# A decoder layer on one core: another table for the order in which five engines interleave seven stages

## The chip, the cores and the metric

The kernel runs on one core of one Trainium2 chip. The metric is the device time of one execution in microseconds (us), lower is better. The engines are TensorE (PE in the profile; PEld is its weight load), VectorE (DVE), ScalarE (ACT), GpSimd (POOL) and SyncE (SP), each with its own instruction queue, which it works off strictly in order.

## The reference, cut to what matters

One layer over 8 sequences of 256 tokens with 256 channels, all in float32: a gated delta-rule attention with a multi-scale convolution, a deformable cross attention (5 sampled positions, 16 heads) and a mixture of 8 experts, each followed by a residual sum and a layer norm.

```python
q, k, v = short_conv_silu(x @ Wq), short_conv_silu(x @ Wk), short_conv_silu(x @ Wv)
delta_out = delta_rule_chunkwise(q, k, v, beta)          # needs (I + A)^-1 of each chunk
ms_out = multiscale_conv(v, ms_w3, ms_w15, ms_w31, ...)  # depthwise taps 3, 15, 31
o = w0 * ms_out + w1 * delta_out + w2 * v                # w = softmax of a small network
x = layernorm(x + rmsnorm(o) @ Wo)
sk, sv = samples of K, V at 5 fractional positions of each head and query
x = layernorm(x + softmax(q . sk) @ sv @ Wo + bo)
x = layernorm(x + moe_top2(x))                           # routed by softmax(x @ w_router)
```

## The kernel before

The first phase takes one sequence (batch) per body, with its work cut into stages that are generators. The stages are: F (projections of k, v, q, their convolution and activation), A1 and A2 (the inverse of the chunk matrix and the delta rule, for two chunks of 128 tokens in one go; its steps are named gram, gramT, P2, P2T, P4, T2T, T8T, T8, W, WT, W2, U, T32T, T32, Y, YT, Y2, V, TT, aT, u0, S0, u1, o1), T1 and T2 (98 taps of the multi-scale convolution on VectorE, two per step: T1 has 32 steps and T2 has 17), L (mixing, gates, output projection, first norm; logit, fuse, gate, rms, oT, attn and norm are steps of it), B (cross attention's projections, tables, and for four of the five sampled positions k the steps gather, dist and hats for two halves) and R (the fifth position, softmax, context, output projection, second norm, router and slots). The second phase runs the 8 experts, the third the last norm.

Up to seven stages of up to four batches are interleaved: a full body runs A2 and T2 and L of batch i+1, B of batch i, R of batch i-1, and F, A1 and T1 of batch i+2. All four compute engines run the same interleaving: `ORDER` (line 105) is one list of stage names, `order` (line 114) gives each name the next step of that stage, and `run` (line 121) lets each engine issue its own part of each step (an engine that has nothing in a step passes it by). So a step's place in the table sets its place in four queues at once; what an engine finds unfinished there, it waits for by semaphore, and everything behind it waits too. SyncE is not ordered by the table. There are two partial bodies (57 to 164 us and 164 to 283 us of the profiled execution: without B and R, then without R), five full ones (283 to 930 us: one written out, four in a loop, lines 994, 1742, 1925), one of A2, T2, L, B and R (930 to 1030 us), then B and R alone, and from about 1140 us the experts.

Names that the steps below touch: a bank ring (line 133) is one or two PSUM banks used in turn, where TensorE may not fill a bank before its reader has read it. VectorE's `evict` (line 1332) reads a bank of the inverse and adds to it: steps T2T, U and V write tile Tb, steps T8T, T32T and TT write Ta, aT writes Tn. Taps (line 1319) read two tiles of SBUF, vpad and acc. The scores of sample k on VectorE (line 1633) need GpSimd's product k (line 1841), which needs ScalarE's copies of the gathered samples (tile gs); score 0, 1 and 2 stand in the steps gather10, gather20 and gather30 of B, score 3 in hats31, score 4 in R's step last. GpSimd also stores the routed rows by four indirect DMAs per body (line 1879, R's step slots), computes the inverse norms rinv (line 1775, A1's step sums), vb and kb (k_chan), the squares of k and q (line 1781), four masked copies XT (lines 1812, 1815, A1's step gramT), the residual x_bo (line 1852, gather30) and the square of the gated output (line 1826, L's step gate). VectorE's copy kn (line 1372, step k_tok) needs rinv. TensorE's step xout multiplies by cT, and VectorE adds the residual to it (line 1554).

Of the kernel before, what the change touches and what calls it, by code (L numbers as in the profile page):

```python
# [23 lines left out]
B, T, D = 8, 256, 256  # L24
# [59 lines left out]
for j in range(B):  # L84
# [7 lines left out]
    A2=INVERSE[HEAD:] + ["u0", "S0", "u1", "o1"],  # L92
    L=["mix", "ms", "statT", "hid", "logit", "fuse", "gate", "rms", "oT", "attn", "norm"],
    A1=["sums", "k_tok", "k_chan"] + INVERSE[:HEAD],
    B=(["x1T", "Qc", "off", "tables", "Qt", "first0", "first1"]
       + [f"{part}{k}{half}" for k in range(NK - 1) for half in range(2)
          for part in ("gather", "dist", "hats")]),
    R=["gather0", "gather1", "turn", "last", "max", "exp", "ctx", "ctxT", "xout", "norm", "x2T", "route",
       "top", "pos", "slots"],
    F=[name + part for name in "kvq" for part in ("", "_conv", "_act")],  # L100
# [2 lines left out]
TAPS_HERE, TAPS_NEXT = [2] * 17, [2] * 32  # L103
SEGMENTS["T2"], SEGMENTS["T1"] = list(range(len(TAPS_HERE))), list(range(len(TAPS_NEXT)))
ORDER = (
# [5 lines left out]
).split()  # L111


# [1899 lines left out]
```

## Time and profile before

| what | value |
|---|---|
| median of 3 runs | 1484.42 us (1482.53 to 1485.69) |
| the profiled execution's own time | 1486.53 us |
| its span in the profile | 1484.4 us |
| TensorE busy | 1179.6 us, 79% of the span |
| VectorE busy | 1109.9 us, 75% |
| ScalarE busy | 741.5 us, 50% |
| GpSimd busy | 394.5 us, 27% |
| mean granted TensorE clock | 0.902 |

The shares are means over phases with different limits: the batches until about 1140 us, where VectorE is busiest, and the experts, where TensorE is. The span runs from the first to the last recorded instruction; the execution's own time is 2.1 us longer, and it lies 2.1 us above the median of the three runs.

### The profile page before, as it was taken

Reading aid. Unit: us, or ns where it says so; the run is one execution under the profiler, and the core shown is the slowest. Engines: PE = TensorE matmul, PEld = TensorE weight load, DVE = VectorE, ACT = ScalarE, POOL = GpSimd, SP = SyncE. Lnnn points to the kernel's source line nnn. Section 1 sums busy time; section 2 is a strip of 40 time slices with the busy share of each in tenths; the row PEclk is TensorE's granted clock in tenths of the full one; section 3 lists DMA queues with packets and bytes.
Section 4 is the critical chain, followed back from the end, with each engine's and each line's share of the span. In section 5 each row is a group of like instructions: output and inputs, shape, how many; then the busy total and the mean of one; then the engine's idle time right before and its main releaser. Section 6 shows DMA issues by size and latency. Waiting matters only on the chain.

```text
span 1484.4 us, 24638 instructions
## 1 busy us (share of the span) xinstructions
PE 1179.6 (79%) x8575; PEld 1001.1 (67%) x8582; DVE 1109.9 (75%) x2387; ACT 741.5 (50%) x1193; POOL 394.5 (27%) x303
## 2 busy tenths in 40 slices
PE   4787798689689778967976896897573599999991
PEld 3675677577577566756866775674442599999991
DVE  5988868898998979898897889853525367777754
ACT  1233378368566637855663675576591233333320
POOL 4204005114412501431151134122121122222233
PEclk8799899999899889989998998998675699999996
DMA  8100100000000000000000000001100244444424
GB/s 322 51 1 0 30 1 2 24 15 16 14 18 23 1 26 12 15 21 9 15 8 25 13 15 9 15 23 63 62 14 7 63 104 105 104 103 103 104 26 131
DMA packets 37797, 63.58 MB, mean 43 GB/s; under 512 B 8573, under 2 KB 27494, under 8 KB 34762
## 3 DMA queue, kind: packets, MB, share of 16 engines
q1 hardware_dynamic: 28250, 44.75, 9.1%
q0 software_dynamic: 9456, 17.71, 5.5%
q8 instruction: 45, 0.74, 0.2%
q14 instruction: 46, 0.38, 0.1%
HBM read 39.36 MB, written 22.09 MB: 41 GB/s over the span
## 4 chain that ended last, share of the span: by engine, by line
PE 46%; DVE 32%; issue 10%; ACT 8%; DMA 2%; POOL 1%; SPq 1%; DVEq 1%; ACTq 0%; POOLq 0%
PE bank L559 42%; DVE acc L1319 10%; PE bank L562 4%; ACT nhat L1017 2%; ACT nhat L1132 2%; DVE Tb L1332 2%; DVE actx L1548 1%; DVE Ta L1346 1%; DVE y L1279 1%; DVE XT L1344 1%; DVE Ta L1332 1%; ACT gT L1017 1%; DVE late L1429 1%; DVE o L1424 1%; DVE late L1426 1%
## 5 line engine op out<-in xcount | busy, mean ns | idle before, releaser
L1319 DVE SCALAR_TENSOR_TENSOR acc<-vpad,msw,acc 128x256 f32<-128x256 f32 x736 | 340.1, 525 | 13.3 <-issue 7.2
L1017 ACT ACTIVATE nhat<-bank 120x512 f32<-120x512 f32 x320 | 174.3, 601 | 46.2 <-PE bank L559 45.0
L559 PE MATMUL bank<-ixp,sel 97*120 97x256 bf16 x640 | 113.0, 294 | 56.2 <-ACT nhat L1017 47.5
L1132 ACT ACTIVATE nhat<-nhat 120x2048 f32<-120x2048 f32 x80 | 153.7, 1921 | 4.4
L559 PE MATMUL bank<-w_part,hT_part 128*128 128x256 f32 x1152 | 140.0, 283 | 0.0
L559 PE MATMUL bank<-xeT_part,w_part 128*128 128x512 f32 (+1 forms) x768 | 137.7, 341 | 1.5 <-DVE xeT_part L1647 1.5
L559 PEld LDWEIGHTS bank<-w_part,hT_part 128*128 128x128 f32 x1152 | 138.7, 192 | 0.0
L1891 POOL DMA_INDIRECT y_rows<-ye,yrow_i x48 | 77.3, 1611 | 225.0 <-DVE ye L1697 217.3
L559 PEld LDWEIGHTS bank<-xeT_part,w_part 128*128 128x128 f32 x768 | 120.0, 192 | 18.8 <-issue 1.9
L559 PEld LDWEIGHTS bank<-ixp,sel 97*120 97x120 bf16 x640 | 73.5, 140 | 87.7 <-ACT nhat L1017 66.2
L1841 POOL TENSOR_TENSOR prod<-gs,Qs 128x512 f32<-128x512 f32 x40 | 56.1, 1402 | 235.4 <-ACT gs L1017 222.3
L1017 ACT ACTIVATE W<-bank 128x512 f32<-128x512 f32 x144 | 83.1, 598 | 62.3 <-PE bank L559 45.2
L1017 ACT ACTIVATE h<-bank,b 128x512 f32<-128x512 f32 (+1 forms) x128 | 72.1, 581 | 56.3 <-PE bank L559 46.9
L559 PE MATMUL bank<-nhat,tab 120*32 120x256 f32 x1280 | 94.3, 416 | 3.6 <-ACT gs L1017 2.3
L559 PE MATMUL bank<-Tb,W 128*128 128x128 f32 x384 | 62.1, 329 | 21.8 <-DVE Tb L1332 21.7
L559 PEld LDWEIGHTS bank<-Tb,W 128*128 128x128 f32 x384 | 58.6, 241 | 27.2 <-DVE Tb L1332 26.7
L1185 ACT ACTIVATE w_part<-w 128x2048 fp32r<-128x2048 f32 x8 | 15.3, 1918 | 116.1 <-PE bank L559 116.1
L1781 POOL TENSOR_TENSOR th<-qk 128x512 f32<-128x512 f32 x16 | 18.3, 1141 | 174.8 <-DVE qk L1286 174.8
L1639 DVE TENSOR_TENSOR hT_part<-h,hT_part 128x768 fp32r<-128x768 f32 x64 | 61.3, 958 | 2.2
L1691 DVE TENSOR_TENSOR ye<-bank,b 128x512 f32<-128x512 f32 x24 | 16.6, 692 | 61.2 <-PE bank L559 60.6
L559 PEld LDWEIGHTS bank<-nhat,tab 120*32 120x32 f32 x1280 | 35.5, 115 | 36.8 <-issue 16.8
L1017 ACT ACTIVATE gT<-bank 128x512 f32<-128x512 f32 x80 | 48.1, 602 | 23.8 <-PE bank L559 23.7
(262 smaller groups left out, 2552.5 us busy)
## 6 DMA issues: line engine op xcount, KB each, us to landing
w<-in_w SPq DMA_DIRECT2D x16, 1024.0 KB, 9.2
expert_in<-gs POOLq DMA_DIRECT2D x6, 1056.0 KB, 13.4
xe<-expert_in SPq DMA_DIRECT2D x8, 792.0 KB, 6.3
xT<-in_xT SPq DMA_DIRECT2D x8, 256.0 KB, 2.8
xT_fusion<-in_xT SPq DMA_DIRECT2D x8, 256.0 KB, 2.7
x_tok<-in_x_tok SPq DMA_DIRECT2D x8, 256.0 KB, 2.6
y_rows<-x SPq DMA_DIRECT2D x8, 256.0 KB, 2.6
fx<-y_rows SPq DMA_DIRECT2D x8, 256.0 KB, 4.7
```

Of the source, the lines that this page charges most:

```text
L559: return nc.tensor.matmul(o, lhsT, rhs, start=first, stop=last)
L562: return nc.tensor.transpose(o, a, eye if ident is None else ident)
L1017: nc.scalar.activation(dst, view(bank), func, **kw).then_inc(was_read(ring, use), 1)
L1132: act.activation(nhat[half][:, :, :], nhat[half][:, :, :], ACT.Relu, scale=-1.0, bias=1.0).then_inc(sem["nhat"], 1)
L1185: act.activation(w2_p[0][:, :, :], w2_sb[j][:, :, :], ACT.Copy)\
L1319: ins = dve.scalar_tensor_tensor(dst, src, w, dst, ALU.mult, ALU.add)
L1332: dve.tensor_tensor(dst, bank[:, :].rearrange("p (h t) -> p h t", h=H), in1, op)\
L1639: dve.tensor_tensor(parts[1], x, parts[0].bitcast(f32), ALU.subtract)\
L1691: dve.tensor_tensor(ye[j][:, 2 * n:2 * n + 2, :], bank[:, :].rearrange("p (t d) -> p t d", t=2), b2_sb[j][:, :].unsqueeze(1).broadcast_to( ...
L1781: pool.tensor_tensor(sq[:, t, :, :], qk[:, t, :, :], qk[:, t, :, :], ALU.mult)\
L1841: pool.tensor_tensor(prod[k % 2][:, :, :, :], gs[:, :, k % 2, :, :], split(Qs[:, :, :], XH), ALU.mult).then_inc(sem["prod"], 1)
L1891: pool.indirect_dma_start(out=y_dram, out_offset=bass.IndirectOffsetOnAxis(ap=yrow_i[j][:, t:t + 1], axis=0), in_=ye[j][:, t, :], in_offse ...
```

## The change

Only the table `ORDER` is replaced. Each stage keeps its own steps in their own sequence and all instructions stay the same, on the same engines. What changes is how the stages' steps alternate, on four engines at once.

```diff
@@ -103,11 +103,11 @@
 ORDER = (
-    "T2 R B A2 R T2 B B A2 A2 A2 T2 R A2 R B T2 T2 B A2 R R B R F T2 A2 T2 T2 B T2 R B F A2 "
...
+    "R B A2 A2 T2 T2 B B A2 R A2 R R B A2 T2 T2 R T2 T2 B A2 F T2 R B R F A2 T2 A2 A2 B T2 "
...
```

Three places of it, from the body in the loop. The first is GpSimd around the indirect stores. In the rows, `prod` is product 1, `rinv` the inverse norms:

```order
 L1841 TENSOR_TENSOR prod<-gs,Qs 128x512
 L1781 TENSOR_TENSOR th<-qk 128x512
-L1879 DMA expert_in<-x,sslot_i 6144x264 x4
 L1841 TENSOR_TENSOR prod<-gs,Qs 128x512
 L1788 TENSOR_SCALAR sums<-sums 128x16
 L1775 TENSOR_TENSOR rinv<-sums,minus_half 128x16
+L1879 DMA expert_in<-x,sslot_i 6144x264 x4
 L1796 TENSOR_TENSOR vb<-vt,beta 128x512
 L1799 TENSOR_TENSOR kb<-kn,beta 128x256
```

The four stores stood ahead of product 1 and of rinv, and now stand behind both. On VectorE one pair of taps more stands between the sums and kn.

The second is GpSimd somewhat later, from the gates (`o<-v_gate,wts`) to the residual; here `prod` is product 2:

```order
 L1821 TENSOR_TENSOR o<-v_gate,wts 128x512
-L1841 TENSOR_TENSOR prod<-gs,Qs 128x512
+L1826 TENSOR_TENSOR o<-late 128x512
 L1812 TENSOR_TENSOR XT_0<-XT_0,masks 128x512
 L1815 TENSOR_TENSOR XT_0<-XT_0,masks 128x512
 L1812 TENSOR_TENSOR XT_1<-XT_1,masks 128x512
 L1815 TENSOR_TENSOR XT_1<-XT_1,masks 128x512
+L1841 TENSOR_TENSOR prod<-gs,Qs 128x512
 L1852 TENSOR_TENSOR x_bo<-x,xb 128x512
-L1826 TENSOR_TENSOR o<-late 128x512
 L1775 TENSOR_TENSOR rrms<-rms,minus_half 128x8
```

Product 2 stood ahead of the four XT copies and now stands behind them; VectorE's score 2 still follows its own part of the step gramT with one pair of taps between.

The third is TensorE from step V (`Ta,W`) to step aT (`qk,kz`); `masks,actx` is ctxT, `xwT,cT` xout, `xT,wqkv` the projection of v, `Tb,W` TT, `ixp,sel` distances, `nhat,tab` a gather. Before:

```order
L559 MATMUL bank<-xT,wqkv 128x256 x4
...
L559 MATMUL bank<-Ta,W_0 128x128 x4
L559 MATMUL bank<-Ta,W_1 128x128 x4
...
L559 MATMUL bank<-ixp,sel 120x256 x4
...
L559 MATMUL bank<-nhat,tab 32x256 x8
...
L559 MATMUL bank<-Tb,W_0 128x128 x4
L559 MATMUL bank<-Tb,W_1 128x128 x4
```

and now:

```order
L559 MATMUL bank<-Ta,W_0 128x128 x4
L559 MATMUL bank<-Ta,W_1 128x128 x4
...
L562 MATMUL bank<-masks,actx 128x128 x4
...
L559 MATMUL bank<-nhat,tab 32x256 x8
...
L559 MATMUL bank<-xwT,cT 128x256 x4
...
L559 MATMUL bank<-ixp,sel 120x256 x4
...
L559 MATMUL bank<-xT,wqkv 128x256 x4
...
L559 MATMUL bank<-ixp,sel 120x256 x4
...
L559 MATMUL bank<-Tb,W_0 128x128 x4
L559 MATMUL bank<-Tb,W_1 128x128 x4
```

Step V came forward past ctxT, the first gather, xout and the projection of v, which now stand between V and TT. On VectorE V is now followed by one pair of taps, then by the eviction of xout, the activation of k and TT; the convolution of v, which stood between V and TT, comes after aT. Further moves on VectorE, all of the same kind: the tables (line 1505) and score 4 stand ahead of the eviction of T32T instead of behind it; three pairs of taps stand between the softmax's maximum and its exponential's readers; the convolution of k follows the context (line 1548) directly; o1 stands ahead of the activation of q; the step gate stands ahead of gramT; and T8T stands behind the step attn with seven pairs of taps between oT and attn.

## Rows read from the trace of the kernel before

**Rows 1.** Busy time by stretch: columns are stretch, its us, busy PE, PEld, DVE, ACT, POOL.

```profile
536.00:667.00 131.00, 105.50 (x828) 88.54 (x816) 113.03 (x252) 79.91 (x130) 37.89 (x28) 0.93 0.05 16
...
930.00:1030.00 100.00, 86.10 (x640) 65.48 (x643) 58.99 (x149) 65.69 (x105) 20.07 (x15) 0.93 0.04 12
```

**Rows 2.** What VectorE waited for in 536 to 667 us (total us, times, longest).

```profile
DVE acc L1319 <- issue: 2.9, 1, 2.9
...
DVE Ta L1332 <- PE bank L559: 2.6, 3, 1.2
...
DVE kn L1372 <- POOL rinv L1775: 1.9, 1, 1.9
...
DVE scm L1536 <- ACT sce L1174: 0.5, 1, 0.5
```

**Rows 3.** VectorE in order of time: start us, us, engine, line, operation, count.

```profile
611.12 1.98 DVE L1365 TENSOR_SCALAR beta<-bth 128x8 f32<-128x8 f32 x1 [0.42 <-ACT bth L1059]
...
617.75 6.49 DVE L1319 SCALAR_TENSOR_TENSOR acc<-vpad,msw,acc 128x256 f32<-128x256 f32 x16
...
630.42 1.64 DVE L1426 TENSOR_TENSOR late<-late,o 128x512 f32<-128x512 f32 x1
...
638.39 2.18 DVE L1319 SCALAR_TENSOR_TENSOR acc<-vpad,msw,acc 128x256 f32<-128x256 f32 x2
```

**Rows 4.** GpSimd in order of time, the same columns.

```profile
610.76 0.98 POOL L1879 DMA_INDIRECT expert_in<-x,sslot_i  x1 [0.30 <-DVE sums L1363]
...
611.74 1.31 POOL L1841 TENSOR_TENSOR prod<-gs,Qs 128x512 f32<-128x512 f32 x1
...
613.49 2.94 POOL L1775 TENSOR_TENSOR rinv<-sums,minus_half 128x16 f32<-128x16 f32 x1
...
637.16 1.72 POOL L1812 TENSOR_TENSOR XT<-XT,masks 128x512 f32<-128x512 f32 x1
```

**Rows 5.** VectorE's operations on tile Tb: duration ns min/median/max.

```profile
L1332 DVE TENSOR_TENSOR Tb<-bank,Ta x48: 676/691/693, 57.8 to 968.3; 128x512 f32<-128x512 f32 x48
```

**Rows 6.** VectorE in order of time, from T32T's second eviction to V.

```profile
553.36 0.69 DVE L1332 TENSOR_TENSOR Ta<-bank,Tb 128x512 f32<-128x512 f32 x1 [0.42 <-PE bank L559]
...
556.05 0.42 DVE L1505 SCALAR_TENSOR_TENSOR tab<-bank,xb 120x256 f32<-120x256 f32 x1 [0.56 <-PE bank L559]
...
572.66 0.67 DVE L1554 TENSOR_TENSOR actx<-bank,x_bo 128x512 f32<-128x512 f32 x1
...
574.51 0.17 DVE L1461 TENSOR_SCALAR ve<-mv 128x2 f32<-128x2 f32 x1
...
578.57 1.49 DVE L1332 TENSOR_TENSOR Tb<-bank,Ta 128x512 f32<-128x512 f32 x2
```

**Rows 7.** TensorE in order of time: ctxT, gather, xout, v projection, V, TT.

```profile
566.80 0.65 PE L562 MATMUL bank<-masks,actx 128*128 128x128 f32 x4 [0.49 <-DVE actx L1548]
...
567.38 1.07 PE L559 MATMUL bank<-nhat,tab 120*32 120x256 f32 x16
...
569.75 1.89 PE L559 MATMUL bank<-xwT,cT 128*128 128x256 f32 x8
...
573.27 1.89 PE L559 MATMUL bank<-xT,wqkv 128*128 128x256 f32 x8
...
575.00 1.95 PE L559 MATMUL bank<-Ta,W 128*128 128x128 f32 x16
...
579.30 2.05 PE L559 MATMUL bank<-Tb,W 128*128 128x128 f32 x16 [0.92 <-DVE Tb L1332]
```

**Rows 8.** TensorE in order of time: the transposition oT and T8T.

```profile
652.19 1.11 PE L562 MATMUL bank<-masks,late 128*128 128x128 f32 x4 [8.20 <-DVE late L1438]
...
653.09 3.62 PE L559 MATMUL bank<-Tb,W 128*128 128x128 f32 x16
```

**Rows 9.** An indirect store of GpSimd and VectorE beside it, 1279 to 1282 us.

```profile
1279.14 1.54 POOL L1891 DMA_INDIRECT y_rows<-ye,yrow_i  x1 [2.37 <-DVE ye L1697]
...
1279.25 2.29 DVE L1657 TENSOR_TENSOR w_part<-w,w_part 128x2048 fp32r<-128x2048 f32 x1 [0.61 <-ACT w_part L1185]
```

8 rows, old and new, of the table ORDER are left out of this document.

## The prediction

> **What bounds it now.** I read the busy time by stretch first. In a full body of 131 us VectorE is busy 113.0 us, TensorE 105.5, ScalarE 79.9 and GpSimd 37.9 [rows 1]. The body of 930 to 1030 us is another matter: VectorE is busy 59.0 of 100 us and TensorE 86.1. So in five full bodies and two partial ones the end is set by VectorE's queue, in two ways: by what it waits for, and by what makes its own operations longer. The reader should see both. The waits are the second view: in one full body TensorE's banks of the inverse cost 2.6 us in three waits, rinv 1.9, the softmax's exponential 0.5, and the loop's edge 2.9 under the name issue, which an order cannot touch [rows 2].
>
> The third view is VectorE in order of time. Sixteen taps take 6.49 us, so a pair costs 0.8 us; but one pair takes 2.18 us, a sum of two SBUF tiles 1.64 where a like operation that reads a bank takes 0.69, and the tiny beta 1.98 [rows 3, 5]. Set against GpSimd's times, each long one ends when an operation of GpSimd ends: the beta at 613.10 with a product that ended at 613.05; the pair at 638.39 runs beside an XT copy of 1.72 us [rows 4]. The 48 evictions into Tb lie between 676 and 693 ns whatever GpSimd does [rows 5]. So a GpSimd product beside a bank reader costs nothing, and beside taps up to 1.4 us (2.18 less 0.8).
>
> **What the change does, part by part.** Nothing is removed or added; every price is a wait, or a lengthening, of VectorE per full body. Gains first.
>
> The tables run on TensorE while VectorE still works on the positions, so that VectorE finds them and then T32T ready: of the waits for Ta the one of 0.42 and that ahead of the second table, 0.56, go [rows 6]. Together 1.0.
>
> Three pairs of taps cover the exponential: 0.5 [rows 2].
>
> The stores take about 1.3 us each (0.98 and an idle 0.30 [rows 4]), and product 1 and rinv stood behind all four. With the stores behind, rinv starts as the sums are in and takes 2.94 and a short step, some 3.3 us [rows 4]; VectorE has three pairs of taps, 2.4 us, and the two beta operations, so 0.3 of the wait of 1.9 stays. Product 1 then runs ahead of the beta, whose 1.98 falls to the 0.17 of a tiny operation, if it ends while VectorE waits for the sums anyway. I take 1.6 + 1.8 = 3.4; at the lower end only the 1.6.
>
> T8T: TensorE came back from an idle 8.2 us and took 3.62 us for it, against 2.05 for the like TT [rows 7, 8]. VectorE stood there for two of the three waits, 2.2 us. Now 7 pairs (5.6) and attn (some 2) lie between oT and T8T's eviction, while TensorE needs 1.1 for oT, 0.6 for the copy, and 2 to 3.6 each for attn and T8T: 5.7 to 9. I take 2.0 as gained; 0.8 at the lower end.
>
> Product 2 no longer falls on the sum at 630.42: 0.95 (1.64 less 0.69 [rows 3, 5]). The squares of k now run while VectorE evicts TT or waits for it: 0.8, between 0 and 1.4.
>
> Gains: 1.0 + 0.5 + 3.4 + 2.0 + 0.95 + 0.8 = 8.65.
>
> The costs lie where cover was taken away. **V.** VectorE evicted V 24.5 us after T32T (578.57 less 554.05 [rows 6]); TensorE had V done at 576.95, 22.9 us after [rows 7]. TensorE drops ctxT, one gather, xout and the v projection from before V, 0.65 + 1.07 + 1.89 + 1.89 = 5.5 [rows 7], which leaves 17.4. VectorE drops the last score and the tables (554.05 to 556.47: 2.4), three pairs (2.4), xout with the second norm's moments (572.66 to 574.68: 2.0 [rows 6]), the activation of k (0.7, an operation of the size of rows 5) and the exponential's wait (0.5), and gains one pair: 17.3. So V is just ready, with nothing to spare. Then xout: TensorE does ctxT, a gather and xout after V, 3.6 us, against VectorE's second half of V and a pair, and 0.8 us of wait is new (between 0 and xout's whole 1.89 [rows 7]). Then TT: distances, the v projection and TT, 1.89 + 2.05 and more [rows 7], against moments and activation, 2.7 us: 1.4 new (0 to 3.9).
>
> **o1** stands one activation and one pair earlier than it did; TensorE must still do the mix for it: 1.1 (0 to 2.05, the length of a whole step).
>
> **Product 2** waits for four XT copies of up to 1.72 us [rows 4]. VectorE's own last mask operation is done when the third XT copy is; it has one pair, lengthened to about 2.1 [rows 3], against the last copy and a product of 1.3 to 1.7: 1.9 (0.6 to 3.4, two copies). The residual behind it then falls on taps: 0.9 (0 to 1.4).
>
> **The logits.** VectorE comes 3 us earlier, TensorE only 2, having one gather less ahead of it: 0.4 new (0 to 1.6). vb and kb, which now lie beside taps, lengthen them within this wait. A bank reader costs nothing there, and SyncE's loads hang on steps far from binding, so I cost both at 0.
>
> Costs: 0.8 + 1.4 + 1.1 + 1.9 + 0.9 + 0.4 = 6.5. Net 2.15 per full body, 10.8 over five. The two partial bodies have neither R nor stores, and the loss at TT and o1 (2.5) stands against T8T and a pair more under rinv (3.5): 1.0 each, 2 in all. The body of 930 us is TensorE's and ScalarE's chain, where R's steps trade places with B's: 0. So 1484.4 less 12.8 is a span of 1471.6, or 1473.7 with the 2.1 us around it; the profiled execution was 2.1 above the median, so **1472** as a median of runs.
>
> **The stores beside taps.** The four stores now run beside taps (1319). No row shows a tap beside a store. The nearest: a store of 1.54 us beside a sum of two SBUF tiles left both as they were [rows 9]. I take 0 for VectorE; the upper bound is 1.0 for each store, as by a product. The Trainium skill, page "SBUF — State Buffer", section "Who interferes with whom", has one port pair for VectorE and GpSimd, held by whoever starts first, and takes a two-input operation to hold only the read side while descriptors need the write side. By it the sum stays as it is, and rows 9 agree; were descriptors blocked and blocking like reads, it would be 1.0 times four a body worse.
>
> **The rivals.**
> (1) Slower: the chain to V is late. It has no spare, and ScalarE runs it: the exponential, four distance copies, a hat of some 1.9 us, then Y, YT, Y2 and four more copies, in order. Everything that delays the exponential on ScalarE delays V, xout and TT as one. For it: ScalarE's steps have come closer together there, and it was never so tight. Against: ScalarE is busy only 79.9 of 131 us [rows 1]. It decides from 2.15 us late, where a full body has won nothing; at 5 us late a body is 2.85 slower, five give 14 more, and the time is about 1484.4 + 14 - 2 = 1496.
> (2) Stores lengthen the taps: 4 us a body, of which the logits' wait takes 0.4 to 1: five bodies lose 5 x (3.3 - 2.15), the partial ones give 2 back: 1488.
> (3) The new waits do not arise, as TensorE runs further ahead than I think (it stood idle 25 us in this body [rows 1]): only product 2 and the residual cost, 2.8. Net 5.85 a body: 1484.4 - 29 - 2 = 1453.
> That the change does not do what it says is no case here: the order of all queues is in the table.
>
> **How the numbers follow.** Forecast 0.60, rival (1) 0.20, (2) 0.08, (3) 0.12. The forecast's own bounds, 1.5 us a body around 2.15, are 1464 to 1480; the range takes in (2) and the nearer half of (1) and of (3): 1457 to 1490. A measurement can tell 0.2%, 3 us, from no change. Faster by more: nearly all of the forecast and (3), 0.70; within 0.2%: 0.07; slower by more: 0.23.
>
> **What would show it.** Right: the distance between equal steps of two bodies falls from 131 to about 128.8; kn's wait falls under 0.5 and beta to 0.2; no wait at tables or T8T; new waits of VectorE for PE at actx (xout), at Ta (TT) and at delta (o1) of about 1 us each, and for GpSimd at the score of sample 2 of about 2. Wrong: waits for Tb at V (rival 1); taps over 2 us beside the stores (rival 2); a TensorE idle under 20 us a body (rival 3); or a body of 930 us that changes by more than 3.

## The result and the profile after

The changed kernel takes **1433.24 us** in the median of 4 runs (1432.14 to 1435.29) against 1483.47 us of the kernel before, with one more run of it (1475.06 to 1485.69, 4 runs): a ratio of 0.967, 95% interval 0.9651 to 0.969. That is 50 us less, where 12 were forecast, and below the forecast range of 1457 to 1490. The profiled execution took 1435.29 us and has a span of 1433.5.

The distance between equal operations of two bodies says where the time went. I take VectorE's first operation on the positions (loc, line 1482), in the trace of before and of after. Ahead of the first loc, in the run-in and the first partial body, 4.0 us went, in the second partial body 4.8, in the five full bodies 8.0, 7.7, 8.3, 8.5 and 9.3 (41.7 before rounding), and in the body of 930 us 2.1; B, R and the experts behind it take 1.7 more. The sum is 50.9, the difference of the spans.

Busy time by stretch of the changed kernel, one full body and the one of 930 us (as [rows 1]):

```profile
641.26:763.70 122.44, 102.87 (x816) 85.61 (x812) 109.41 (x252) 79.78 (x129) 40.08 (x28) 0.97 0.05 16
883.87:986.87 103.00, 88.41 (x658) 66.93 (x661) 56.88 (x143) 67.49 (x105) 20.84 (x16) 0.92 0.11 38
```

VectorE's busy time is 3.6 us less than in [rows 1], with the same operations, so these are lengthenings that are gone; TensorE's is 2.6 less, though it does the same matmuls, and its granted clock is 0.97 instead of 0.93. What VectorE waits for in that body:

```profile
DVE acc L1319 <- issue: 1.5, 1, 1.5
DVE lg L1401 <- PE bank L559: 1.5, 1, 1.5
DVE sc L1633 <- POOL prod L1841: 1.2, 1, 1.2
DVE lmx L1415 <- ACT lex L1106: 1.1, 1, 1.1
DVE kn L1372 <- POOL rinv L1775: 0.8, 1, 0.8
...
DVE Ta L1332 <- PE bank L559: 0.2, 1, 0.2
```

Against [rows 2], the 2.6 at Ta are 0.2, rinv's 1.9 are 0.8, the exponential's 0.5 are gone, and the loop's edge has 1.5 instead of 2.9. New are the logits and product 2; the wait for the exponential of the gates (lmx) was 0.5 and is 1.1. xout and o1, for which I had new waits of 0.8 and 1.1, have none. VectorE in order of time, from beta to the taps behind product 2's wait (as [rows 3]):

```profile
704.63 0.18 DVE L1365 TENSOR_SCALAR beta<-bth 128x8 f32<-128x8 f32 x1 [0.27 <-ACT bth L1059]
...
709.92 4.83 DVE L1319 SCALAR_TENSOR_TENSOR acc<-vpad,msw,acc 128x256 f32<-128x256 f32 x12
...
722.93 0.69 DVE L1426 TENSOR_TENSOR late<-late,o 128x512 f32<-128x512 f32 x1
723.65 0.69 DVE L1429 TENSOR_TENSOR late<-late,o 128x512 f32<-128x512 f32 x1
...
730.21 2.70 DVE L1319 SCALAR_TENSOR_TENSOR acc<-vpad,msw,acc 128x256 f32<-128x256 f32 x2
734.07 0.69 DVE L1633 TENSOR_REDUCE sc<-prod 128x32 f32<-128x512 f32 x1 [1.16 <-POOL prod L1841]
734.68 2.08 DVE L1319 SCALAR_TENSOR_TENSOR acc<-vpad,msw,acc 128x256 f32<-128x256 f32 x4
```

GpSimd beside it, the last two of the four stores (as [rows 4]):

```profile
710.66 0.97 POOL L1879 DMA_INDIRECT expert_in<-x,sslot_i  x1 [0.30 <-issue]
711.94 3.65 POOL L1879 DMA_INDIRECT expert_in<-x,sslot_i  x1 [0.30 <-issue]
```

Beta has fallen from 1.98 to 0.18 and both sums of SBUF tiles stand at 0.69. Twelve taps beside the stores take 4.83, 0.8 a pair, the pace of [rows 3]. A pair beside an XT copy takes 2.70, and the four taps at 734.68, of which GpSimd's residual (734.00 to 735.28) meets the first, take 2.08 instead of 1.67.

**The body in three parts.** VectorE's rows say what it lost, not what set the end. For that a body is cut at two matmuls of TensorE: the first behind TT (step aT, `qk,kz`) and the first of the logits (`fw,late`). The *start* runs from loc to aT, the *row* from aT to the logits, the *rest* to the next loc. In the kernel before, the fourth full body, TensorE:

```profile
715.26 2.05 PE L559 MATMUL bank<-qk,kz 128*128 128x128 f32 x16 [1.40 <-DVE Ta L1332]
...
752.69 2.04 PE L559 MATMUL bank<-fw,late 128*128 128x120 f32 x16
```

with loc at 673.98 and at 804.93: 41.3, 37.4 and 52.2. In the changed kernel, with loc at 641.26 and 763.70:

```profile
676.23 2.05 PE L559 MATMUL bank<-qk,kz 128*128 128x128 f32 x16
...
714.12 2.04 PE L559 MATMUL bank<-fw,late 128*128 128x120 f32 x16
```

35.0, 37.9 and 49.6. The chain that ended last in the kernel before (start us, us, what; the longest pieces of that stretch), and the busy times in the row (columns as [rows 1]), show who holds it:

```profile
724.02 12.87 PE bank L559 x94
...
738.71 3.12 PE bank L559 x28
...
742.92 4.18 PE bank L559 x32
```

```profile
715.26:752.69 37.43, 36.03 (x297) 30.18 (x297) 30.45 (x89) 25.79 (x45) 12.44 (x11) 1.00 0.06 22
```

TensorE does: it is busy 36.0 of the 37.4 us. From 720.5 to 723.9 the chain runs through VectorE's steps of the router, and for some 2 us through copies of ScalarE. VectorE's waits for the sums (1.4) and for rinv (1.9) and its long beta all lie in that stretch, and none is on the chain. Means over the second to fourth full body, for all kernels of this study; *slow* is the time by which groups of matmuls took over 0.3 us longer than the shortest group of the same form and count in these traces, and is contained in the parts (how matmuls are put into groups moves it by up to 1 us):

| kernel | median us | start | row | rest | body | slow |
|---|---|---|---|---|---|---|
| before | 1483.47 | 40.4 | 37.4 | 52.5 | 130.3 | 7.9 |
| after | 1433.24 | 34.7 | 37.9 | 49.6 | 122.2 | 4.4 |
| b_stores_behind | 1483.74 | 39.9 | 38.3 | 51.7 | 129.8 | 6.9 |
| b_mix_and_stores | 1481.14 | 40.7 | 37.3 | 52.2 | 130.2 | 7.6 |
| b_chain_and_stores | 1467.62 | 36.7 | 38.8 | 51.6 | 127.1 | 6.1 |
| b_product2_late | 1478.43 | 39.7 | 36.5 | 53.1 | 129.3 | 5.4 |
| b_t8t_covered | 1468.36 | 40.8 | 37.4 | 50.3 | 128.5 | 9.4 |
| b_conv_behind | 1485.16 | 38.7 | 40.3 | 52.1 | 131.2 | 8.8 |
| b_conv_and_t8t | 1467.61 | 38.9 | 40.6 | 49.9 | 129.5 | 9.5 |
| n_chain_late | 1460.24 | 39.9 | 36.4 | 50.2 | 126.6 | 6.7 |
| n_conv_ahead | 1460.27 | 37.5 | 38.2 | 48.8 | 124.6 | 6.7 |
| n_stores_ahead | 1444.51 | 34.9 | 37.9 | 51.2 | 123.9 | 6.0 |
| n_product2_early | 1441.30 | 35.1 | 38.8 | 49.4 | 123.2 | 6.2 |
| n_gate_only | 1437.95 | 35.1 | 37.9 | 49.5 | 122.5 | 5.8 |
| n_t8t_uncovered | 1452.36 | 35.9 | 37.9 | 52.2 | 126.0 | 7.2 |
| x_two_pairs | 1441.52 | 34.5 | 37.9 | 49.7 | 122.1 | 4.6 |
| x_three_pairs | 1445.78 | 34.2 | 37.9 | 50.0 | 122.1 | 5.2 |
| y_first_copy | 1450.05 | 38.6 | 37.9 | 49.7 | 126.2 | 8.1 |
| y_pairs_alone | 1458.76 | 34.7 | 41.6 | 49.5 | 125.8 | 6.0 |
| y_copy_and_pairs | 1477.36 | 36.8 | 42.5 | 49.7 | 129.1 | 9.7 |

So the change is 5.7 us in the start, 2.9 in the rest, and nothing in the row. TensorE's own matmuls ran slower in the kernel before: *slow* is 3.5 less, and TensorE's busy time in these three bodies 2.1 less (105.8 and 103.7). Not all of that is time won: b_t8t_covered is 1.8 us a body faster than the kernel before with a *slow* that is 1.5 higher. Medians of kernels run together are against runs of the kernel before of 1481.8 to 1482.5 us.

### The profile page after: what moved, and what is told of

It is laid out like the page before. It is cut to its first block, busy times and chain, and to the rows that moved or that the text cites. A ratio compares the mean times of both kernels' runs of the same rounds, so it can differ in the third digit from the quotient of the medians.

```text
span 1433.5 us, 24652 instructions
## 1 busy us (share of the span) xinstructions
PE 1171.7 (82%) x8582; PEld 989.7 (69%) x8582; DVE 1083.7 (76%) x2387; ACT 743.1 (52%) x1193; POOL 407.1 (28%) x303
## 4 chain that ended last, share of the span: by engine, by line
PE 46%; DVE 23%; issue 13%; ACT 10%; POOL 5%; DMA 2%; SPq 1%; DVEq 1%; ACTq 0%; POOLq 0%
PE bank L559 42%; DVE acc L1319 7%; PE bank L562 4%; ACT nhat L1017 3%; ACT nhat L1132 2%; POOL XT L1812 1%; DVE Ta L1332 1%; DVE Tb L1332 1%; SPq L469 1%; POOL prod L1841 1%; ACT W L1017 1%; POOL XT L1815 1%; DVE o L1424 1%; DVE y L1279 1%; DVE XT L1344 1%
## 5 line engine op out<-in xcount | busy, mean ns | idle before, releaser
L1319 DVE SCALAR_TENSOR_TENSOR acc<-vpad,msw,acc 128x256 f32<-128x256 f32 x736 | 328.3, 510 | 9.1 <-issue 4.6
L559 PEld LDWEIGHTS bank<-ixp,sel 97*120 97x120 bf16 x640 | 75.2, 142 | 77.3 <-ACT nhat L1017 49.6
L1775 POOL TENSOR_TENSOR rstd<-ve,minus_half 128x2 f32<-128x2 f32 x16 | 13.7, 855 | 172.6 <-DVE ve L1461 172.6
L562 PE MATMUL bank<-masks,gT 128*128 128x128 f32 x320 | 51.9, 296 | 10.6 <-ACT gT L1017 10.6
```

The lines of the kernel that those rows point to most:

```text
L559: return nc.tensor.matmul(o, lhsT, rhs, start=first, stop=last)
L562: return nc.tensor.transpose(o, a, eye if ident is None else ident)
L1319: ins = dve.scalar_tensor_tensor(dst, src, w, dst, ALU.mult, ALU.add)
```

## The experiments

The names say from where a kernel starts: b_ from the kernel before, n_, x_ and y_ from the changed one. A stretch is a piece of the table in which old and new hold the same steps; the diffs give its steps in order (T1 and T2 are one pair of taps each).

### One stretch of the new table at a time

**b_stores_behind**: the stretch with the mix, o1 and the stores.

```diff
-L.mix T1 B.hats10 F.q_act T1 A2.o1 L.ms B.gather11 B.dist11 R.slots B.hats11 A1.sums L.statT T1 T1
-A1.k_tok B.gather20 B.dist20 T1 L.hid T1 T1 T1 T1
+B.hats10 B.gather11 L.mix B.dist11 A2.o1 F.q_act T1 L.ms B.hats11 T1 A1.sums T1 T1 L.statT T1
+A1.k_tok T1 B.gather20 B.dist20 T1 R.slots T1 T1 L.hid
```

> The kernel before, with one stretch of the new table: between the last q_conv tap and the k activation's score. In it lie the mix, o1, the four stores (now behind rinv and product 1), two pairs of taps under rinv. The waits and lengthenings that this stretch lost in the changed kernel come to 4.2 us per full body (kn's wait, beta's 1.98, the sums' wait, stretched pairs), half of what a body won. Theory (each stretch earns what VectorE loses there in waits and lengthenings, and the stretches add): full bodies shorter by 3.5 to 4.5 us, time about 1483 - 21 = 1462. Rival (the gain exists only with the rest of the table, as VectorE runs into banks that TensorE has not filled as soon as it is 4 us earlier): under 1.5 us a body, 1476 or more.

Measured: ratio 1.0016 (1.0 to 1.0033): nothing, the rival. VectorE's wait at the sums and its long beta are gone, rinv's wait is 0.8, and it stands elsewhere (VectorE in order of time, one full body):

```profile
738.51 0.42 DVE L1385 TENSOR_TENSOR delta<-bank,rinv 128x256 f32<-128x256 f32 x1 [2.04 <-PE bank L559]
...
744.76 0.18 DVE L1365 TENSOR_SCALAR beta<-bth 128x8 f32<-128x8 f32 x1 [0.27 <-ACT bth L1059]
...
748.05 0.69 DVE L1372 TENSOR_TENSOR kn<-bank,rinv 128x512 f32<-128x512 f32 x1 [0.81 <-POOL rinv L1775]
...
757.05 0.18 DVE L1401 TENSOR_TENSOR lg<-bank,fb 128x24 f32<-128x24 f32 x1 [2.18 <-PE bank L559]
```

VectorE lost 4.1 us of waits and lengthening (rinv 1.1, sums 1.2, beta 1.8), and 4.2 us of wait for o1 and the logits took their place. That is how a wait off the chain looks when it is removed. In the kernel before VectorE reached the logits only 0.7 us later than it could (2.8 us behind their first matmul, where it comes 2.1 behind in every kernel in which it waits for them), so hardly more than that could be won by being earlier.

**b_product2_late** and **n_product2_early**: the stretch with the logits, the gate and product 2, put in (as below) and taken back out (the reverse, in the changed kernel).

```diff
-T1 A1.k_chan B.hats20 T1 B.gather21 T1 L.logit A1.gram L.fuse B.dist21 T1 B.hats21 A1.gramT
-B.gather30 B.dist30 T1 L.gate
+T1 T1 T1 A1.k_chan B.hats20 L.logit A1.gram L.fuse B.gather21 L.gate B.dist21 A1.gramT T1
+B.hats21 B.gather30 B.dist30 T1
```

> The kernel before, with only the stretch of the new table from the k activation's score to the gather of score 2: three more pairs ahead of the table of the second half, the gate ahead of gramT, the second product behind the four XT copies. In the changed kernel this stretch lost 3.05 us per full body against before. Theory (stretches add): a full body longer by 2 to 3, time about 1483 + 13 = 1496. Rival (the loss comes only because VectorE arrives earlier there in the changed kernel; the stretch by itself costs nothing): within 3 us of the kernel before.

> The changed kernel, with that same stretch (k activation's score to the gather of score 2) put back to the old order. Theory (stretches add): 2 to 3 us per full body won, about 1433 - 15 = 1418. Rival (the wait for the product is only where VectorE's lead over GpSimd and TensorE shows, and comes back at T8T or at the next table): within 4 us of 1433.

Measured: 0.998 (0.9964 to 0.9996) and 0.9729 (0.9712 to 0.9745), against 0.967 of the changed kernel: the stretch is worth 4 us in the old table and 8 in the new one, where I expected it to cost. The row goes with it: 36.5 against 37.4, and 38.8 against 37.9. One gather (1.07 us, [rows 7]) fewer stands ahead of the logits on TensorE. The stretch moves other steps too, so that it is the gather is read from the order and the row, and was not tried alone.

**b_t8t_covered** and **n_t8t_uncovered**: the stretch behind it, put in and taken out.

```diff
-B.hats30 T1 T1 A1.P2 T1 T1 T1 L.rms T1 A1.P2T A1.P4 A1.T2T B.gather31 T1 L.oT T1 T1 A1.T8T T1 T1
-T1 B.dist31 L.attn T1 L.norm A1.T8 T1 T1 B.hats31 T1 T1 T1
+T1 B.hats30 A1.P2 L.rms T1 T1 A1.P2T A1.P4 A1.T2T B.gather31 L.oT T1 T1 T1 T1 T1 T1 T1 B.dist31
+L.attn A1.T8T T1 L.norm T1 B.hats31 T1 T1 T1 T1 T1 A1.T8 T1
```

> The kernel before, with only the stretch of the new table behind the gather of score 2: rms, seven pairs of taps between oT and T8T with attn's copy ahead, the gate hats behind. In the changed kernel this stretch won 3.2 us per full body (T8T's waits 2.2 and one stretched pair). Theory (stretches add): a full body shorter by 2.5 to 3.2, time about 1483 - 15 = 1468. Rival (TensorE, not the order, sets T8T: the taps only move and the wait comes at the norm or at the loop's edge): under 1 us a body, 1479 or more.

> The changed kernel with the stretch behind the gather of score 2 put back to the old order, T8T with one pair of cover instead of seven. b_t8t_covered won 14 us by the reverse. Theory (this stretch adds to the others wherever it stands): waits for T8T of 2.2 us back, 2.5 to 3 us per full body and the last body's 3 to 4: about 1433 + 16 = 1449. Rival (in the new table TensorE runs ahead, so T8T is ready with one pair of cover): under 1 us a body, 1438.

Measured: 0.9916 (0.9894 to 0.9938), 14 us won, and 0.9798 (0.9776 to 0.9821), 19 us lost: the theory both times. The rest of a body changes by 2.2 and 2.5 us. T8T's wait lies on the chain, as VectorE's own queue holds most of the chain behind the logits; in n_t8t_uncovered the start grew by 1.3 us as well.

**b_mix_and_stores**: the stretch of b_stores_behind and the one ahead of it.

```diff
-A2.u0 T2 T2 R.route R.top T2 A2.S0 T2 T2 B.hats01 B.gather10 R.pos F.v_act F.q F.q_conv A2.u1 B.dist10
+A2.u0 R.route T2 R.top A2.S0 T2 T2 T2 B.hats01 B.gather10 A2.u1 B.dist10 T2 R.pos F.v_act F.q F.q_conv
...
```

> The kernel before with two adjoining stretches of the new table: the one that b_stores_behind had, and the one before it (from the router's projection to q's forward conv: S0, hats of the second half, the second update u1 and the distances of sample 1 earlier). In b_stores_behind VectorE waited 2.05 us per body for TensorE's mix at o1 and 2.1 at the logits, which ate what rinv, beta and the sums had given. Theory (the stretch before brings u1 and the hat of sample 1 earlier, so that TensorE has the mix done as VectorE comes to o1; stretches help one another): o1's wait gone, 2 to 3 us per full body won, 1483 - 13 = 1470. Rival (TensorE cannot be earlier there since the whole chain from V on is as late as before): o1's wait stays, 1480 or more.

Measured: 0.9994 (0.998 to 1.0007). Both were partly right: o1's wait is gone, as the theory had it, and nothing is won, for VectorE now stands at the router's bank, 2.28 us, and at the logits, 2.2. The start (40.7) has not moved.

**b_chain_and_stores**: these two and the one ahead of them, from T32T to the update; and **n_chain_late**: that one alone put back in the changed kernel.

```diff
-T2 T2 B.Qt A2.T32 R.max R.exp B.first0 R.ctx F.k T2 A2.Y T2 T2 B.first1 T2 R.ctxT B.gather00 F.k_conv
-A2.YT B.dist00 R.xout T2 T2 F.k_act A2.Y2 F.v T2 A2.V B.hats00 B.gather01 F.v_conv A2.TT B.dist01
-R.norm A2.aT R.x2T
+T2 R.max T2 T2 B.Qt A2.T32 F.k T2 R.exp B.first0 R.ctx F.k_conv A2.Y T2 A2.YT A2.Y2 B.first1 T2 A2.V
+T2 R.ctxT B.gather00 R.xout B.dist00 F.k_act F.v B.hats00 A2.TT B.gather01 R.norm T2 A2.aT R.x2T T2
+F.v_conv B.dist01
...
```

> The kernel before with three adjoining stretches of the new table, from T32T to the k activation's score: the softmax and the chain to V, xout, TT and the update; the router and u1; the mix, o1 and the stores. The last alone gave nothing (VectorE stood 2.05 us for the mix), the last two gave nothing (VectorE stood 2.28 us for the router's bank instead of 0.7). Theory (what ends last between 50 and 84 us of a body is TensorE's row of steps up to the logits, which starts when VectorE has handed over V, TT and the update; only an earlier V makes VectorE's gains at rinv, beta and the sums count): router's and mix's waits both gone, 4 to 6 us per full body won, about 1483 - 25 = 1458. Rival (the wait moves on once more, to the logits, as TensorE is short of time in the whole of the old table): 1478 or more.

> The changed kernel with the stretch from T32T to the update put back to the old order: two more pairs ahead of V, xout ahead of V, the v conv ahead of TT. By VectorE's own waits in the changed kernel this stretch gave only 1.0 us a body. Theory (an earlier V is what lets all that follows count): waits for the router's bank and at the mix come back and a full body is 3 to 5 us longer, 1433 + 20 = 1453. Rival (the stretch is worth what VectorE shows in it): 1 us a body, 1438.

Measured: 0.9901 (0.9865 to 0.9937), 15 us won, less than the 25 of the theory; and 0.9863 (0.9841 to 0.9885), 27 us lost, more than its 20. Put in, it brought the start to 36.7 from the 40.7 of b_mix_and_stores, while the row grew by 1.5 and VectorE waits 2.3 at the logits: what is won is the start. Of all stretches this one is worth most, and my sum had it as a cost.

### One step at a time

**n_stores_ahead**: the changed kernel with the four stores ahead of product 1 and rinv.

```diff
 L.ms
+R.slots
 B.hats11
...
 T1
-R.slots
 T1
```

> The changed kernel, with one step put back: the four stores stand again ahead of product 1 and of rinv on GpSimd. Theory (prediction's step: they cost rinv's wait 1.6 and beta's 1.8): kn's wait back at 2 to 4 us and beta at about 2, full body longer by 3 to 4, 1433 + 17 = 1450. Rival (product 1 and rinv are early enough in the whole new table): under 1 us a body, 1438 or less.

Measured: 0.9755 (0.9732 to 0.9779), 11 us lost. kn waits 2.13 us again, but beta hardly lengthens (0.32; product 1 starts only behind it). Start and row stay as they are; 1.5 us of the 1.7 a body appear in the rest. VectorE comes to the logits too late to wait for them, and a product of the gates (line 1423), 0.69 elsewhere, takes 1.71:

```profile
724.07 0.17 DVE L1401 TENSOR_TENSOR lg<-bank,fb 128x24 f32<-128x24 f32 x1
```

That is 4.2 us behind the logits' first matmul, where it was 2.1 with a wait of 1.46. So VectorE's time in the row does count as far as it makes VectorE the later one at the logits: rinv's wait is worth something in the new table, and up to 0.7 us in the old one. 17 us was too much.

**n_gate_only**: the changed kernel with product 2 ahead of the four XT copies (in spite of its name, nothing but this step moves).

```diff
+B.hats21
 A1.gramT
 T1
-B.hats21
```

> The changed kernel with one step put back: product 2 ahead of the four XT copies on GpSimd again; all else new, the gate too. n_product2_early, which put back this and its neighbours, was slower by 8 us than the changed kernel: 1.6 a body. Theory (product 2 beside the two sums of SBUF tiles is what costs there): both sums at 1.64 to 1.77 again, the wait for the product (1.16) gone, XT's second stretch (0.84) gone: about 0, 1433 within 4; the 8 us were then the gate and the three pairs. Rival (product 2 alone explains it): 1440.

Measured: 0.9697 (0.9672 to 0.9722), 4.7 us slower by the medians; the interval overlaps that of the changed kernel. The sums of SBUF tiles stayed at 0.69, not at 1.64, since product 2 still stands behind the square of the gate on GpSimd, which comes after both; VectorE waited 1.26 for an XT copy instead of 1.16 for the product. Product 2's place behind the XT copies costs nothing and may be worth up to 5 us. Its place behind the gate was not tried alone.

**n_conv_ahead**: the changed kernel with the forward conv of v ahead of TT's eviction.

```diff
 F.v
 B.hats00
+F.v_conv
 A2.TT
...
 T2
-F.v_conv
 B.dist01
```

> The changed kernel with one step put back: the forward conv of v (3.05 us of VectorE) ahead of TT's eviction instead of behind it. In n_chain_late, as in the kernel before, TensorE's row from the first matmul behind TT (kz by the squares: aT) to the logits took 36.5 to 37.9 us, as in the changed kernel, and only its start moved (40 to 41 us after the body's first position operation, 35 in the changed kernel). Theory (that start is what counts, and the conv ahead of TT delays it by its own 3 us): start at 38, full body 3 us longer, 1433 + 15 = 1448. Rival (TensorE needs 2 us for TT anyway, so most of the conv is hidden): under 1.5 us a body, 1440 or less.

Measured: 0.9844 (0.9807 to 0.9881), 27 us lost, as much as by the whole stretch in n_chain_late. The start grows by 2.9 us and the body by 2.4; over all five full bodies it is 14.9 us in all. TensorE waits for TT to be read:

```profile
701.45 2.05 PE L559 MATMUL bank<-qk,kz 128*128 128x128 f32 x16 [1.94 <-DVE Ta L1332]
```

3.1 us more lie in the second partial body, and 9.4 ahead of the first loc (174.8 against 165.4; over all kernels of this study that stretch ends between 164.8 and 174.8). Those arise in the first partial body, which has the same step. Its aT starts at 92.7 instead of 88.6, behind a longer wait for TT, and the matmuls behind it run at about half their pace (TensorE in order of time):

```profile
92.71 3.78 PE L559 MATMUL bank<-qk,kz 128*128 128x128 f32 x16 [3.36 <-DVE Ta L1332]
...
104.81 3.73 PE L559 MATMUL bank<-xT,wqkv 128*128 128x256 f32 x8
```

From aT to the logits of that body, first in this kernel, then in the changed one:

```profile
92.70:131.00 38.30, 35.44 (x186) 30.08 (x187) 25.91 (x60) 10.07 (x21) 6.04 (x5) 0.79 0.00 1
88.60:121.40 32.80, 28.49 (x188) 23.63 (x187) 28.54 (x68) 10.14 (x21) 6.09 (x6) 1.00 0.00 1
```

So of the 27 us some 15 are the five bodies, and 5.5 are a row at a granted clock of 0.79 instead of 1.00.

**b_conv_behind** and **b_conv_and_t8t**: the same step moved in the kernel before, alone and with the stretch of b_t8t_covered.

```diff
-F.v_conv
 A2.TT
 B.dist01
 R.norm
 A2.aT
 R.x2T
+F.v_conv
 A2.u0
```

> The kernel before with a single step moved: the forward conv of v (3.05 us of VectorE) from ahead of TT's eviction to behind the transposes of the second norm's result, as in the changed kernel. n_conv_ahead, the reverse in the changed kernel, cost 27 us, moved the start of TensorE's row behind TT by 2.8 us and the logits by 3.6. Theory (the row's start sets the body, one for one, with a constant 52.4 us from the logits to the body's end in the old table): start at 38.5 instead of 41, logits at 76 instead of 78.5, body 2.5 us shorter, 1482 - 13 = 1469. Rival (in the old table TT itself comes out of TensorE only as the conv ends, so that VectorE waits for TT instead): start and body within 0.7 us of before, 1478 or more.

> The same single step, together with the stretch that b_t8t_covered had (seven pairs and attn's copy ahead of T8T), which gave 14 us alone. Theory (one edit shortens the way to the logits, the other the way from there, so the two add): 1469 - 14 = 1455. Rival (as above, the conv gives nothing in the old table): 1466 to 1470.

Measured: 1.0022 (1.0005 to 1.0039), and 0.9915 (0.9881 to 0.9949), the same as b_t8t_covered without it. The start did come 1.7 us earlier, and the row became 2.9 longer. Two pairs of taps and now the conv too stand between aT and the router on VectorE, so that it reaches the router no earlier; ScalarE's exponential of the router waits for VectorE, the copy of the gathered rows stands behind it, and TensorE behind that:

```profile
723.80 1.07 PE L559 MATMUL bank<-nhat,tab 120*32 120x256 f32 x16 [1.70 <-ACT gs L1017]
725.45 0.79 PE L559 MATMUL bank<-ohs,masks 128*128 128x128 f32 x2 [0.58 <-DVE ohs L1596]
...
727.74 2.39 PE L559 MATMUL bank<-xT,wqkv 128*128 128x256 f32 x8
```

The changed kernel has the two pairs and the conv ahead of the router as well, and VectorE ends the router's operations 11.3 us behind the first matmul of aT, against 10.4 here. What differs is TensorE's order: in the new table the update (u1, `vb,Ta` and `S,wTn`) and a distance stand ahead of the router's matmuls (step pos, `ohs,masks`) and cover them, and in the changed kernel TensorE waits for neither the gather nor these:

```profile
687.76 0.40 PE L559 MATMUL bank<-ohs,masks 128*128 128x128 f32 x2
```

b_chain_and_stores has both moves and a row of 38.8 instead of 40.3. That u1's place is the missing half is read from the traces and was not tried alone.

### Attempts to go below the changed kernel

**x_two_pairs** and **x_three_pairs**: pairs of taps from the end of the body to where VectorE waits.

```diff
 B.hats20
+T1
 L.logit
 A1.gram
 L.fuse
+T1
 B.gather21
...
 B.hats31
-T1
-T1
```

(the third goes to between the pair behind gramT and hats21).

> The changed kernel with two pairs of taps moved from the end of the body to where VectorE still waits: one ahead of the logits (wait 1.46), one between the Gram matrix's masks and the gate (wait for the exponential 1.13). Theory (a pair costs 0.8 wherever it stands, so a wait that it covers is won): 1.46 and 1.13 fall to 0.7 and 0.3, 1.6 us per full body, 1433 - 8 = 1425. Rival (TensorE and GpSimd behind it are delayed by as much, as the XT copies start from the gate): 1432 or more.

> As x_two_pairs, and one pair more between the XT copies and the score that waits for product 2 (wait 1.16). Theory: that wait falls to 0.3, but the pair runs beside an XT copy and takes up to 2 us instead of 0.8, so that little is won by it: 1425 within 3. Rival (a pair beside GpSimd costs as much as two, and nothing is won): 1428 to 1433.

Measured: 0.9732 (0.9716 to 0.9749) and 0.9765 (0.9743 to 0.9787), 8 and 13 us slower. The wait for the logits fell to 0.66 as expected, the exponential's only to 0.9, the full bodies stayed at 122.1, and the time went up in the part ahead of the first loc (2.1 and 6.0 us) and in the second partial and first full body (2.7 and 3.5). x_three_pairs lies outside its rival's range too. Covering these waits won nothing.

**y_first_copy**, **y_pairs_alone**, **y_copy_and_pairs**: the start eased on TensorE's side, on VectorE's, on both.

```diff
+A2.Y
 B.first0
 R.ctx
 F.k_conv
-A2.Y
...
-T2 T2
...
-F.v_conv
+T2 T2
...
 T2
+F.v_conv
 R.pos
```

(The two lines with A2.Y are y_first_copy, the others y_pairs_alone: two pairs from ahead of V and ctxT to the conv's place, and the conv behind the last pair of T2.)

> The changed kernel with the step Y (the first of the four products of the chain to V, with its copies on ScalarE) ahead of the first hat of sample 0 instead of behind it. Theory (ahead of TT VectorE and TensorE are both without a gap, so making TensorE's side alone earlier gives nothing): within 4 us of 1433. Rival (the chain over ScalarE's copies is the bound there): start of the row 1.5 us earlier, 1433 - 7 = 1426.

> As y_copy_and_pairs, but Y left where the changed kernel has it. Theory: VectorE is 1.6 us earlier at V and TensorE is not, so VectorE waits there and the row starts no earlier: within 4 us of 1433. Rival (VectorE alone is the bound ahead of TT): 1433 - 7 = 1426.

> The changed kernel with Y ahead of the first hat, and two pairs of taps taken from ahead of V and of xout to the place of the v conv behind TT, and that conv to behind the last pair of its group. Both sides of V are eased. Theory (TensorE's row starts 1.6 us earlier, as VectorE has two pairs less ahead of TT): 1.2 to 1.6 us per full body, 1433 - 7 = 1426. Rival (the router's bank then waits, or the mix for the last pair): 1433 or more.

Measured: 0.9784 (0.9738 to 0.9831), 0.9856 (0.9828 to 0.9884) and 0.9979 (0.9956 to 1.0002): 17, 26 and 44 us slower. The first two lie outside both expectations; the third is on its rival's side, which had named the mix as a place for the wait but no such loss. y_pairs_alone left the start at 34.7 as its theory said, but the row grew by 3.7: ScalarE's activation of v waits 4.55 us for the conv, its copy of q's projection stands behind that, and TensorE's mix waits for the copy (TensorE in order of time):

```profile
715.26 4.52 PE L559 MATMUL bank<-acc,kmix 128*128 128x256 f32 x12 [3.07 <-ACT pre L1017]
```

y_first_copy made Y earlier and everything behind it later. TensorE stood idle for a copy, and then sixteen matmuls that take 2.05 elsewhere took 3.78:

```profile
674.23 3.78 PE L559 MATMUL bank<-W 128*128 128x128 f32 x16 [2.30 <-ACT W L1017]
```

at a granted clock of half:

```profile
674.23:677.90 3.67, 3.67 (x17) 3.67 (x18) 3.67 (x5) 1.03 (x2) 0.43 (x1) 0.50 0.01 2
```

The body grew by 4.0 us, and *slow* by 3.7. In the same kernel a gap of 2.51 us ahead of T32T was followed by sixteen matmuls in 2.05, so the length of a gap alone does not decide. None of the variants beats the changed kernel, the fastest of the twenty.

## Why the prediction missed

The side and the direction were right; the size was a quarter of it. By parts, a full body was forecast at 2.15 us less and came out at 8.1 less; over all five that is 41.7 us where I had 10.8. The partial bodies, the stretch ahead of the first loc and the body of 930 us gave 10.9 where I had 2.

**The step that failed** is the first: "in five full bodies ... the end is set by VectorE's queue". It held in parts only. VectorE's waits and lengthenings were counted one for one, gains and costs alike, without asking which of them lay on the chain of waits. In the row TensorE holds the chain, and what VectorE wins there counts only as far as VectorE is the later one at the logits. Ahead of it VectorE, ScalarE and TensorE hand over to one another; behind it the chain is mostly VectorE's queue, and there the prediction's way of counting held.

- **V, xout, TT** (costs 0.8 + 1.4): the sum's worst term. With the 1.5 for the tables and the exponential I had the start 0.7 longer; it is 5.7 shorter. V was just ready, as I worked out, and the "no spare" did not hurt, since TensorE behind V is without a gap. What I did not price is that the conv of v (3.05) and two pairs of taps no longer stand in the start, ahead of TT, for which TensorE waits: I counted VectorE's total, in which a moved conv is worth nothing. VectorE's waits in the start fell from 2.5 us to 0.2. n_conv_ahead and n_chain_late show it, 27 us each, 2.9 and 5.3 us of it in the start of every body.
- **rinv and beta** (3.4), **squares of k** (0.8), **o1** (1.1), **logits** (0.4): the row. kn's wait fell to 0.81, not to 0.3, and beta to 0.18 as forecast; o1's wait did not arise in the new table and was 2.04 in b_stores_behind, the logits' is 1.46, not 0.4. Net gain forecast 2.7, found -0.5, and b_stores_behind gave nothing. But n_stores_ahead lost 11 us: with the stores ahead, VectorE comes late to the logits in the new table, and the loss falls into the rest.
- **T8T** (2.0): right in mechanism and size; 2.2 and 2.5 in the rest, by two experiments.
- **Product 2 and the sums** (+0.95 - 1.9 - 0.9): the product's wait is 1.16, not 1.9; the residual cost the taps 0.4, not 0.9, and the second sum, beside which it ran before, gained 1.08 (1.77 to 0.69), which I had not counted. Together with T8T the rest was forecast 0.15 shorter and is 2.9 shorter. n_gate_only puts product 2's place behind the XT copies at nothing or a small gain, where I had 1.9 and 0.9 lost.
- **The stores beside taps** (0): right. Twelve taps took 4.83 beside them, though one store lasted 3.65. The Trainium skill, page "SBUF — State Buffer", section "Who interferes with whom", has a two-input operation of VectorE hold the read side alone while descriptors need the write side; these rows agree with it.
- **TensorE's clock**: I had it in one place, T8T's 3.62 against 2.05, and did not see that it is a term of its own. Granted clock in the kernel before at T32T and at T8T, behind idle times of 4.25 and 6.28 us:

```profile
681.36:684.80 3.44, 3.44 (x16) 3.44 (x17) 2.27 (x4) 0.00 (x0) 0.00 (x0) 0.51 0.09 24
784.41:787.50 3.09, 3.09 (x17) 3.09 (x17) 1.45 (x3) 0.60 (x1) 0.00 (x0) 0.54 0.00 0
```

and in the changed kernel, the same two steps:

```profile
648.66:650.60 1.94, 1.94 (x16) 1.86 (x16) 1.73 (x4) 0.00 (x0) 0.00 (x0) 1.00 0.10 25
746.40:748.30 1.90, 1.90 (x19) 1.90 (x18) 1.86 (x6) 0.00 (x0) 0.00 (x0) 1.00 0.35 37
```

That is the lower level, 1.2 GHz, against 2.4. The matmuls of the tables (`xwT,ctxT`) now stand ahead of T32T, and the idle time there is 2.71 us; attn ahead of T8T takes the slow matmuls in its place. *Slow* fell from 7.9 to 4.4 us a body. Not every short gap keeps the higher level: 2.30 us of idle time in y_first_copy were followed by the lower one. That the moved gaps cause this part of the gain, and how much of it lies on the chain, is argued from these rows, y_first_copy and n_conv_ahead; no run moved one gap alone.

Of the rivals, (1) did not occur: the chain to V was not late. (2) did not either. (3), "the new waits do not arise", was nearest with 1453, and right on xout, TT and o1; it still charged 2.8 for product 2. My own sign for it, a TensorE idle under 20 us a body, came true (122.44 less 102.87 is 19.6). Rival (3) was still 20 us above the measured time: no rival had the conv.

The gains are not additive. Put in alone, the stretches of the stores, of product 2 and of T8T gave 0, 4 and 14 us; the first with one neighbour gave 1, with two 15. Taken out alone, those of product 2, T8T and V cost 8, 19 and 27, which with the 11 of the single store step is 65 of 50 us. In parts one kept the next wait from arising for the other, as the waits at o1, the router's bank and the logits show.

## What to carry over

In an interleaved kernel, cut the body at a few matmuls that all variants share and see which engine holds the chain in each part; price the waits that lie there, and others only as far as they make an engine the later one where it meets the holder; and count the work that stands between the holder and its next free step, even if it is only moved. Test a reordering whole and by taking pieces out of it, since pieces put in one by one into the old order can show nothing. And look at the duration of the first matmuls behind each idle time of TensorE: here they took 3.5 us less in a body that became 8.1 shorter, and in n_conv_ahead one longer wait was followed by 16 us of matmuls at the lower level.

## What the runs showed of the hardware

- Identical full bodies of one kernel ran at two paces. In b_mix_and_stores, two that follow one another:

```profile
414.19:542.43 128.24, 104.39 (x826) 87.35 (x825) 110.97 (x252) 80.75 (x131) 39.93 (x28) 0.96 0.06 16
542.43:674.04 131.61, 107.67 (x825) 91.10 (x824) 111.82 (x252) 80.13 (x130) 40.15 (x28) 0.92 0.05 15
```

  3.4 us more, and 3.3 more of busy TensorE, at a lower granted clock. The old table's spread from run to run (1475 to 1486 in 4 runs) is several times that of the new one (1432 to 1435 in 4).
- The last of four equal indirect stores took 3.65 us, the others 0.97 to 1.09, and so in each full body looked at; no wait of another engine is put down to it. With the stores ahead of product 1 (n_stores_ahead) the last took 0.97 too.
- A pair of taps beside an XT copy took 2.70 us, more than the 2.18 of [rows 3].
